# Gate, up and attention projections as single fp32 matmuls in place of three products of rounded halves

## What was changed

The three matmuls of rounded halves become one matmul whose operands are read as fp32, in the gate and up products and in the helper `three` that all projections of attention and the adapter's keys and values use. The copies on ScalarE that wrote the high halves write the whole fp32 value into the same place. The steps that compute the low halves stay, and so do the waits for them. The down product keeps its two matmuls.

```diff
@@ half_tile: gate and up
-            hi, lo = (self.columns(part, which, j, k) for part in range(2))
-            pe.matmul(out, hi, xT[:, HI, k, :], start=(k == 0), stop=False)
-            pe.matmul(out, hi, xT[:, LO, k, :], start=False, stop=False)
-            mm = pe.matmul(out, lo, xT[:, HI, k, :], start=False, stop=(k == NK - 1))
+            mm = pe.matmul(out, self.columns(HI, which, j, k).bitcast(F32), xT[:, HI, k, :].bitcast(F32),
+                           start=(k == 0), stop=(k == NK - 1))
...
@@ projections of attention, adapter keys and values
         def three(out, lhsT, rhs, start, stop):
 
-            pe.matmul(out, lhsT(HI), rhs(HI), start=start, stop=False)
-            pe.matmul(out, lhsT(HI), rhs(LO), start=False, stop=False)
-            return pe.matmul(out, lhsT(LO), rhs(HI), start=False, stop=stop)
+            return pe.matmul(out, lhsT(HI).bitcast(F32), rhs(HI).bitcast(F32), start=start, stop=stop)
...
@@ the copies on ScalarE, seven in all, in this manner
-        act.activation(sh.xT[:, HI, k, :], sh.ps[:, self.x_bank(b, k), :], ACT.Copy).then_inc(sh.s_hi, 1)
+        act.activation(sh.xT[:, HI, k, :].bitcast(F32), sh.ps[:, self.x_bank(b, k), :], ACT.Copy).then_inc(sh.s_hi, 1)
...
-        act.activation(self.tile(HI, j), self.raw_gate_up(j), ACT.Copy).then_inc(self.s_gu_hi, 1)
+        act.activation(self.tile(HI, j).bitcast(F32), self.raw_gate_up(j), ACT.Copy).then_inc(self.s_gu_hi, 1)
```

More of the change, by code:

```diff
@@ L1171, in cut_qkv @@
                 act.wait_ge(sh.s_w[k], 16)
-                act.activation(w[:, HI, k, :], sh.raw_qkv(k), ACT.Copy).then_inc(sh.s_w_hi, 1)
+                act.activation(w[:, HI, k, :].bitcast(F32), sh.raw_qkv(k), ACT.Copy).then_inc(sh.s_w_hi, 1)
         for t in range(1, NT, 2):
@@ L1227, in _ @@
                 act.wait_ge(s_raw_aw, 16)
-                act.activation(aw[:, HI, :, :], raw_aw[:, :, :], ACT.Copy).then_inc(s_aw_hi, 1)
+                act.activation(aw[:, HI, :, :].bitcast(F32), raw_aw[:, :, :], ACT.Copy).then_inc(s_aw_hi, 1)
             if kind == "xt":
@@ L1231, in _ @@
                 act.wait_ge(s_xt, (base + b) * NK + k + 1)
-                act.activation(xT[:, HI, k, :], short, ACT.Copy).then_inc(s_xhi, 1)
+                act.activation(xT[:, HI, k, :].bitcast(F32), short, ACT.Copy).then_inc(s_xhi, 1)
             if kind == "wpcut":
@@ L1235, in _ @@
                 act.wait_ge(s_raw_wp[k % 2], 16 * (k // 2 + 1))
-                act.activation(wp[:, HI, k, :], res[:, k % 2, :], ACT.Copy).then_inc(s_wp_hi, 1)
+                act.activation(wp[:, HI, k, :].bitcast(F32), res[:, k % 2, :], ACT.Copy).then_inc(s_wp_hi, 1)
             if kind == "vcopy":
@@ L1292, in _ @@
                 act.wait_ge(s_yt, b * NK + k + 1)
-                act.activation(yT[:, HI, k, :], short, ACT.Copy).then_inc(s_yhi, 1)
+                act.activation(yT[:, HI, k, :].bitcast(F32), short, ACT.Copy).then_inc(s_yhi, 1)
         f2.outer_act(act, 0, True)
```

## The computation

```python
def ffn(x):                                   # w_gate, w_up: (1376, 512), w_down: (512, 1376)
    xf = x / 128.0
    inter = silu(xf @ w_gate.T) * (xf @ w_up.T)
    inter_q = trunc(clip(inter * 128.0, -128.0, 127.0)).astype(int8)
    return trunc(clip((inter_q @ w_down.T) * 128.0, -128.0, 127.0)).astype(int8)

def attn(x):                                  # w_attn: (1536, 512), w_proj: (512, 512), wte: (10, 512)
    q, k, v = split(x @ w_attn.T); q, k = rope(q), rope(k)
    y = softmax(causal(q @ k.T / sqrt(16))) @ v
    _, ak, av = split(wte @ w_attn.T)
    y = y + gating * softmax(q @ ak.T / sqrt(512)) @ av
    return y @ w_proj.T

x = x + 0.5 * ffn(layernorm(x))
x = x + attn(layernorm(x))
x = x + 0.5 * ffn(layernorm(x))
```

## Baseline

| | before |
|---|---|
| median of 3 runs, us | 1253.95 (1249.46 to 1257.16) |
| the profiled execution's own time, us | 1259.51 |
| its span, us | 1257.4 |
| TensorE matmul busy, us (share of the span), instructions | 1195.7 (95%), 6780 |
| TensorE weight load busy, us | 861.3 (69%), 6780 |
| VectorE busy, us | 852.6 (68%), 2152 |
| ScalarE busy, us | 558.5 (44%), 967 |
| GpSimd busy, us | 309.0 (25%), 458 |
| mean granted clock of TensorE | 0.979 |
| TensorE's share of the chain of waits that ended last | 77% |

### Its profile

How to read it: one execution, slowest core, us unless ns; L and a number is a source line. 1 busy time by engine, 2 the same in 40 slices (tenths; PEclk the granted TensorE clock), 3 DMA queues, 4 the chain that set the end, 5 groups by cost and what they waited for, 6 DMA issues and landing times.

```text
span 1257.4 us, 20016 instructions
## 1 busy us (share of the span) xinstructions
PE 1195.7 (95%) x6780; PEld 861.3 (69%) x6780; DVE 852.6 (68%) x2152; ACT 558.5 (44%) x967; POOL 309.0 (25%) x458
## 2 busy tenths in 40 slices
PE   6999999999897989999999999999899899999997
PEld 5878888888684545556655565654468788888886
DVE  4765655557657888898889889886544655565444
ACT  4533323323311565665565556556653333233332
POOL 4710000002311244533343434346325100000000
PEclk9999999999887898999999999999999999999999
DMA  5502011041031112122212221235023220200101
GB/s 198 165 27 84 1 51 50 0 151 51 7 102 65 55 60 69 53 90 84 78 53 90 81 78 54 86 115 175 18 82 111 78 68 1 101 0 10 58 1 51
DMA packets 55196, 86.41 MB, mean 69 GB/s; under 512 B 6659, under 2 KB 27779, under 8 KB 55107
## 3 DMA queue, kind: packets, MB, share of 16 engines
q1 hardware_dynamic: 54819, 84.76, 20.2%
q10 hardware_dynamic: 288, 0.52, 0.1%
HBM read 47.12 MB, written 12.58 MB: 47 GB/s over the span
## 4 chain that ended last, share of the span: by engine, by line
PE 77%; DVE 12%; issue 4%; ACT 3%; DMA 2%; POOL 2%; SPq 1%; ACTq 0%; DVEq 0%; POOLq 0%
PE all_ps L362 12%; PE all_ps L337 11%; PE all_ps L338 11%; PE all_ps L339 11%; PE all_ps L1117 5%; PE all_ps L946 5%; PE all_ps L1077 4%; PE all_ps L1102 4%; PE all_ps L947 4%; PE all_ps L948 4%; DVE all_ps L1497 3%; SPq L916 1%; PE all_ps L1125 1%; PE all_ps L1063 1%; DVE small_prod L450 1%
## 5 line engine op out<-in xcount | busy, mean ns | idle before, releaser
L337 PE MATMUL all_ps<-all_xT,weights_gate_up 128*128 128x512 f32 (+1 forms) x704 | 277.3, 394 | 0.9 <-DVE all_xT L430 0.9
L339 PE MATMUL all_ps<-all_xT,weights_gate_up 128*128 128x512 f32 (+1 forms) x704 | 276.3, 392 | 0.0
L338 PE MATMUL all_ps<-all_xT,weights_gate_up 128*128 128x512 f32 (+1 forms) x704 | 276.1, 392 | 0.0
L1497 DVE CUSTOM_DVE_ANT_0 all_ps<-all_ps,outer_late 128x384 f32<-128x384 f32 (+3 forms) x512 | 241.5, 510 | 41.4 <-PE all_ps L1077 40.0
L1281 ACT ACTIVATE inner_probs<-all_ps 128x512 f32<-128x512 f32 (+1 forms) x352 | 187.5, 557 | 143.0 <-PE all_ps L1102 138.4
L362 PE MATMUL all_ps<-outer_down,inner_inter 128*128 128x512 f32 (+1 forms) x704 | 167.7, 394 | 3.4 <-ACT inner_inter L398 3.4
L450 DVE SCALAR_TENSOR_TENSOR small_prod<-small_sign,small_prod 128x512 f32<-128x512 bf16 (+1 forms) x120 | 92.9, 774 | 96.9 <-ACT small_sign L393 64.8
L337 PEld LDWEIGHTS all_ps<-all_xT,weights_gate_up 128*128 128x128 f32 (+1 forms) x704 | 131.9, 187 | 32.7 <-issue 3.1
L338 PEld LDWEIGHTS all_ps<-all_xT,weights_gate_up 128*128 128x128 f32 (+1 forms) x704 | 131.8, 187 | 29.8
L339 PEld LDWEIGHTS all_ps<-all_xT,weights_gate_up 128*128 128x128 f32 (+1 forms) x704 | 131.5, 187 | 29.8
L362 PEld LDWEIGHTS all_ps<-outer_down,inner_inter 128*128 128x128 f32 (+1 forms) x704 | 130.4, 188 | 30.4 <-ACT inner_inter L398 3.8
(11 more groups left out here) (133 smaller groups left out, 1684.4 us busy)
## 6 DMA issues: line engine op xcount, KB each, us to landing
weights_stacks<-weights_parts SPq DMA_DIRECT2D x384, 64.0 KB
staging_raw<-in_w_gate_up SPq DMA_DIRECT2D x17, 512.0 KB, 3.7
h<-all_res SPq DMA_DIRECT2D x32, 256.0 KB, 2.1
all_xa<-h SPq DMA_DIRECT2D x8, 1024.0 KB, 5.8
all_res<-h SPq DMA_DIRECT2D x32, 256.0 KB, 2.7
staging_raw<-in_w_downT SPq DMA_DIRECT2D x20, 256.0 KB, 3.3
all_res<-in_x SPq DMA_DIRECT2D x16, 256.0 KB, 3.5
out_y<-all_res SPq DMA_DIRECT2D x16, 256.0 KB, 2.1
```

What stands on the lines that cost most here:

```text
L337: pe.matmul(out, hi, xT[:, HI, k, :], start=(k == 0), stop=False)
L338: pe.matmul(out, hi, xT[:, LO, k, :], start=False, stop=False)
L339: mm = pe.matmul(out, lo, xT[:, HI, k, :], start=False, stop=(k == NK - 1))
L1497: ins = dve.tensor_tensor_reduce(scores, scores, late[:, T - m:T], 1.0, -3e38, ALU.add, ALU.max, top[:, g % 2, t, h:h + 1])
```

## On the chip

The edit cost 11.3% of the run time.

| | before | after |
|---|---|---|
| median, us | 1254.3 | 1395.14 (1392.07 to 1397.71, 4 runs) |
| the profiled execution's own time, us | 1259.51 | 1397.71 |
| its span, us | 1257.4 | 1395.5 |
| mean granted clock of TensorE | 0.979 | 0.988 |

The kernel became slower: the ratio to before is 1.1126, with a 95% interval of 1.108 to 1.1172. The median grew by 140.8 us, the span of the profiled execution by 138.1 us.

What follows compares the result with a forecast made beforehand. TensorE was taken to bound the kernel. Gate and up lose 134 us, attention 49, less 12 for shrinking waits and 5 for narrow key products: about 166 us more, 1420 us, between 1385 and 1450.

Steps and rivals of the forecast that it cites:

- The price of an fp32 product: 512 columns on TensorE: 0.87 us estimated for one fp32 matmul, against 0.68 us for the three rounded ones.
- The strongest way to the other side: Fp32 product is two passes of 0.227 us, saving 0.227 us each, near 1040 us; faster by over 1%: 0.04.
- The cuts: Steps computing halves, including low halves nobody multiplies any more: they stay and lie off the path.
- The sum of 166 us: Whole kernel: 134 us from gate and up plus 49 from attention, less 12 for waits and 5 for key products.
- 0.19 us per product: Each exchanged product of 512 columns on TensorE loses 0.19 us, 0.87 against 0.68.
- the choice of 0.87 us: Estimated fp32 time for 512 columns, a little under the adapter's 0.89 us and the value product's 0.91 ns per column.
- 12 us were given back: Attention: TensorE's waits for VectorE shrink, an estimated 12 us off the 49 us loss there.
- the prediction had 5: Adapter's narrow key products in attention: an estimated 5 us saved.
- 134 predicted: Gate and up: 704 products at 0.19 us lost each give 134 us.
- 32 predicted: Attention: 256 products cost 49 us, less 12 for shrinking waits and 5 for narrow key products, 32 us.

Runs made afterwards that it cites:

- gate and up alone: Against the kernel before, only the gate and up matmuls became fp32, reading rounded high halves; attention kept its three products: 1365.0 us, ratio 1.0874.
- attention alone: Against the kernel before, only the helper `three` became one fp32 matmul on rounded high halves; gate and up kept three products: 1281.41 us, ratio 1.0208.
- four rounded products: Against the kernel before, low x low was added as a fourth rounded matmul in gate, up and `three`: 1450.66 us, ratio 1.1557.
- the five longer kernels: The changed kernel (1395.14 us), fp32 only in gate and up (1365.0) or `three` (1281.41), gate and up matmuls halved (1399.45), a fourth rounded matmul (1450.66).

## Looking back

### Why the prediction was right, and where its sum was too large

**The main cause of the measured outcome:** one fp32 matmul of 512 columns keeps TensorE for 0.858 us, the three rounded matmuls that it replaced for 0.68 us; 960 products became about 0.178 us longer on the engine that sets the time. Of these 171 us, 141 came through: the kernel went from 1254.3 to 1395.1 us, and the prediction of 1420 us (1385 to 1450) held it.

**The price of an fp32 product was read from products that the kernel already had.** The prediction saw that the adapter's fp32 matmuls were recorded as two instructions each, and that 512 columns of them took 0.89 us. That was right: the 704 gate and up products became 1408 instructions, 176 of them in 75.53 us. When each was cut into two of 256 columns, with twice the weight loads, an instruction took 0.216 us instead of 0.429, and the kernel 1399.5 instead of 1395.1 us: the columns set the pace, not the loads. A quarter of 0.858 is 0.2145 us, a little under the 0.227 of a rounded matmul, so an fp32 product takes the time of four passes; with four rounded matmuls instead of three, the kernel took 1450.7 us. The runs do not tell four passes from two at half the pace. The Trainium skill has four on its page "FP8 and Floating Point Precision", section "TensorE Precision Notes": true fp32 takes 4 passes through the array, high and low halves in all four pairings. This case's trace agrees in the time, with 0.858 us for 512 columns at the full clock. By that page the fourth pairing, low with low, which the kernel before left out, is what the change pays for; no run here shows the pairings themselves.

**The strongest way to the other side, two passes of 0.227 us and a kernel of 1040 us, fell.** It needed the recorded pairs to be paced by weight loads. With the gate and up matmuls cut in half and their weight loads doubled, busy for 57 of 65 us, a stretch of 88 products took 75.97 us instead of 75.53.

**The cuts lie off the path, as predicted.** VectorE, ScalarE and GpSimd are about as busy as before (848.0, 552.4 and 306.4 us, after 852.6, 558.5 and 309.0), although nobody multiplies the low halves any more. TensorE's recorded waits for the low halves of the feed-forward's activations are 4.5 us in all, 6.1 before. A kernel without the cuts was not tried, so that they cost nothing is argued from these waits and not shown.

**The sum of 166 us was 25 too large: two terms were mis-sized and one, the clock, was left out.** First, the price: 0.19 us per product was predicted, 0.178 measured, which is 960 x 0.012 = 11.5 us. The step that failed is the choice of 0.87 us. It was taken from rows of narrow matmuls: the adapter's eight instructions of 128 columns took 0.89 us, 0.111 us each and so 0.445 for 512 columns, while an instruction of 512 columns took 0.429. Second, the waits that a longer product swallows: 12 us were given back, for attention alone; TensorE's idle time (span less busy time) fell from 61.7 to 46.6 us, 15.1 us, of which 8.3 in attention and the rest in the layers. Third, the clock: the mean granted clock was 0.979 in the profile before and 0.988 after; the share not granted, times the span, is 26.4 us before and 16.7 after, 9.7 us less lost. (Time that TensorE idled at the lower clock is in both figures, so the two overlap.) All three errors go the same way, so none hid another. The same account for the other kernels, all against the profiled execution before:

| kernel | products x price, us | TensorE idle | clock not granted | sum | span measured |
|---|---|---|---|---|---|
| the whole change | 960 x 0.178 = 170.9 | -15.1 | -9.7 | 146.1 | 138.1 |
| gate and up alone | 704 x 0.178 = 125.3 | -8.3 | -12.8 | 104.2 | 103.7 |
| attention alone | 256 x 0.178 = 45.6 | -8.9 | -7.2 | 29.5 | 21.6 |
| four rounded products | 960 x 0.227 = 217.9 | -15.3 | -10.5 | 192.1 | 190.0 |

The account closes within about 2 us where attention keeps its rounded matmuls, and comes out 8 us too high in both kernels with fp32 in attention. Two things in the traces lie in that gap. The adapter's 16 products of 10 columns took 7.99 us before and 3.49 us after: 4.5 us saved, where the prediction had 5 (a part of it is the lower clock that they met before, which the table counts already). And where attention's products stand in a row, ten rounded matmuls took 2.31 us and eight fp32 instructions 3.44: 0.693 us for three and 0.86 for an fp32 product, a price of 0.167 us and not 0.178, an estimated 3 us less on 256 products. That the two make up the whole 8 us is not shown. By timed medians gate and up alone cost 110.2 us (134 predicted) and attention alone 26.6 us (32 predicted).

What stays open is why the clock was granted more. Its two levels are 2.4 GHz (1.00) and 1.2 GHz (0.50). Most of the time at the lower one lies at the start of attention: there the kernel before has 0.81 over the 90 us from 330 us, and the whole of attention 0.96 against 0.98 after. TensorE stands and waits there between short stretches of work, but that is not all: before, the clock fell to 0.50 at about 370.6 us, in the middle of 48 matmuls of 10 columns that followed each other without a gap; after, 32 instructions did that work, and the clock stayed at 1.00 until they were done. No run isolated longer products from fewer narrow ones or shorter waits, and the runs of before alone range from 0.979 to 0.986.

### What to carry to other kernels

Before exchanging several rounded matmuls for one fp32 matmul, look in the same profile for a matmul that is fp32 already, count its instructions per product and the distance of the starts: here one fp32 product costs 0.858 us and a rounded one 0.227 us, so three rounded ones are cheaper and four are dearer. Fewer instructions are no gain in themselves: TensorE's matmul instructions fell from 6780 to 5800 and the kernel became 11% slower. On an engine that is busy 95% of the span most of such a price comes through, 140.8 of 170.9 us here; waits that shrank, the clock and the narrow products gave back the rest. Read the price from matmuls as wide as those that are to change: the adapter's narrow ones had it 4% too high (0.89 us for 0.858).

### What the runs showed of the hardware that was not expected

- A quarter of an fp32 product is shorter than a rounded matmul over the same 512 columns: 0.2145 against 0.227 us. What the 12 ns more per rounded matmul are was not tested; a weight load in the open does not fit, since fp32 instructions of 256 columns follow each other every 0.216 us with a weight load of 190 ns for each, as long as a rounded one's.
- Weight loads of 190 ns disappear behind instructions of 0.216 us: with their number doubled they were busy for 57.22 of 65 us, and each added instruction, load and all, cost 2.5 ns. The Trainium skill's page "TensorE: Matmul & The Clock Gate", section "The mechanism", lists weight loads as overlapping with running matmuls only when their row groups differ, though a sentence above that list also names a background weight buffer. Here loads and matmuls all span 128 rows and overlap, so the list does not hold for this case.
- The longer kernels were granted more clock: 0.979 to 0.986 in the runs of before, 0.985 to 0.994 in those of the five longer kernels, most of the difference in attention. That the longer work is the cause is not shown.
